# Steps at five stage joints of an eight-stage transformer kernel placed otherwise

**Trace summary.** The page is one execution under the profiler, slowest core; times in us unless marked ns, Lnnn a source line. Parts: engine busy times, 40 slices in busy tenths (PEclk is TensorE's granted clock), DMA queues, the critical chain, the costliest instruction groups (busy, mean ns, idle before and its releaser), DMA issues.

```text
span 607.7 us, 9241 instructions; the slowest of 8 cores (602.1 to 607.7 us)
## 1 busy us (share of the span) xinstructions
PE 486.4 (80%) x3418; PEld 414.2 (68%) x3418; DVE 444.9 (73%) x783; ACT 295.7 (49%) x535; POOL 175.6 (29%) x167
## 2 busy tenths in 40 slices
PE   3878999988899977687768769793788578997794
PEld 2778999877679865565567658683787454554694
DVE  3786889899448788998757849999656876664444
ACT  3453656545247745699847511000133366766431
POOL 0131121768203462445411266083002300000001
PEclk9898999989799997889899958898888799999897
DMA  8475420000001120132103200010000100200001
GB/s 240 138 230 181 123 79 28 14 15 15 13 1 42 59 83 13 62 95 62 40 1 89 83 0 1 27 53 26 1 26 19 52 27 5 76 1 1 0 2 36
DMA packets 12428, 31.23 MB, mean 51 GB/s; under 512 B 2400, under 2 KB 4832, under 8 KB 12000
## 3 DMA queue, kind: packets, MB, share of 16 engines
q1 hardware_dynamic: 10560, 25.27, 14.0%
q0 software_dynamic: 1536, 4.72, 2.4%
q10 hardware_dynamic: 288, 0.66, 0.4%
HBM read 27.75 MB, written 2.88 MB: 50 GB/s over the span
## 4 chain that ended last, share of the span: by engine, by line
PE 49%; DVE 27%; ACT 10%; issue 8%; DMA 3%; POOL 2%; DVEq 0%; POOLq 0%; ACTq 0%
PE banks L849 8%; DVE all_lut_buffers L563 4%; PE banks L867 4%; PE banks L2304 4%; PE banks L2335 3%; PE banks L2221 3%; ACT a_probs L1522 3%; PE banks L1437 3%; PE banks L2282 2%; PE banks L1409 2%; DVE all_x_all L720 2%; DVE a_big L1980 2%; PE banks L1365 2%; PE banks L1817 2%; PE banks L1392 2%
## 5 line engine op out<-in xcount | busy, mean ns | idle before, releaser
L584 POOL TENSOR_SCALAR all_lut_bit<-all_lut_buffers 128x384 uint8<-128x384 bf16 (+1 forms) x36 | 43.5, 1208 | 108.4 <-DVE all_lut_buffers L563 75.2
L541 ACT ACTIVATE all_lut_buffers<-all_lut_low_bit,all_lut,all_lut_steps 128x384 f32<-128x384 bf16 x96 | 66.1, 705 | 7.0 <-DVE all_lut_buffers L563 7.0
L563 DVE COPY_PREDICATED all_lut_buffers<-all_lut_bit,all_lut_buffers 128x384 f32<-128x384 uint8 x84 | 65.9, 784 | 3.2 <-ACT all_lut_buffers L541 2.0
L709 POOL TENSOR_TENSOR all_rstd<-all_mean_var,all_eps 128x2 f32<-128x2 f32 x16 | 3.3, 208 | 210.1 <-DVE all_mean_var L699 205.9
L1522 ACT ACTIVATE a_probs<-banks 128x1024 f32<-128x1024 f32 (+1 forms) x48 | 45.9, 956 | 17.6 <-PE banks L1409 13.4
L1605 DVE TENSOR_REDUCE a_q_pad<-banks 128x4 f32<-128x1024 f32 x32 | 38.6, 1221 | 12.4 <-PE banks L1392 12.2
L849 PE MATMUL banks<-all_xT,f_act 128*128 128x256 f32 x280 | 44.9, 291 | 2.9 <-DVE all_xT L759 2.9
L849 PE MATMUL banks<-all_xT,f_mul 128*128 128x256 f32 x280 | 43.4, 286 | 0.0
L849 PEld LDWEIGHTS banks<-all_xT,f_act 128*128 128x128 f32 x280 | 38.0, 194 | 4.1 <-DVE all_xT L759 3.8
L1392 PE MATMUL banks<-a_kT,a_qT 128*128 128x512 f32 x96 | 35.7, 445 | 6.1 <-DVE a_q_pad L1603 5.7
L867 PE MATMUL banks<-f_down,f_h 128*128 128x256 f32 (+2 forms) x184 | 31.5, 300 | 9.2 <-DVE f_h L921 9.2
(11 more groups left out here) (230 smaller groups left out, 1256.9 us busy)
## 6 DMA issues: line engine op xcount, KB each, us to landing
all_shared<-in_a_q SPq DMA_DIRECT2D x4, 512.0 KB, 10.7
a__26112_54<-in_a_out SPq DMA_DIRECT2D x3, 512.0 KB, 12.4
all_shared<-in_f_act SPq DMA_DIRECT2D x1, 1024.0 KB, 7.5
all_shared<-in_f_mul SPq DMA_DIRECT2D x1, 1024.0 KB, 10.3
all_shared<-in_f_down SPq DMA_DIRECT2D x1, 1024.0 KB, 13.0
a__26112_54<-in_f_act SPq DMA_DIRECT2D x2, 512.0 KB, 9.0
a__26112_54<-in_f_mul SPq DMA_DIRECT2D x2, 512.0 KB, 8.4
a__26112_54<-in_f_down SPq DMA_DIRECT2D x2, 512.0 KB, 4.2
```

The costliest lines, as they stand in the source:

```text
L541: self.nc.scalar.activation(self.leaf(c, v), self.low_bit[:, c % 2], ACT.Identity, scale=self.steps[:, v:v + 1], bias=self.lut[:, 2 * v:2 ...
L563: dve.copy_predicated(to, self.bit[:, c % 2, 3 - bit], of).then_inc(self.merged, 1)
L584: pool.tensor_scalar(to, of, self.THRESHOLDS[k], None, ALU.is_ge).then_inc(self.compared, 1)
```

**Starting point.**

- time, median of 3 runs (lowest, highest): 608.73 us (607.14, 611.59)
- the profiled execution: 609.5 us, span 607.7 us on the slowest core
- TensorE matmul, busy: 486.4 us, 80%
- VectorE, ScalarE, GpSimd, busy: 73%, 49%, 29%
- granted TensorE clock, mean of core 0: 0.921
- chain that ended last, by engine: PE 49%, DVE 27%, ACT 10%, issue 8%

**Task.**

```python
x = layernorm(x + L0_attn(x));  x = layernorm(x + L0_ffn(x))   # 16 query heads on one key head; Hadamard, silu
x = layernorm(x + L1_attn(x));  x = layernorm(x + L1_ffn(x))   # 16 causal heads of 16 with rope; ternary weights, silu
x = layernorm(x + L2_attn(x));  x = layernorm(x + L2_ffn(x))   # below; ternary weights, sigmoid
x = layernorm(x + L3_attn(x));  x = layernorm(x + L3_ffn(x))   # 32 heads of 8 on 8 key heads, rope; weights from a table, silu

def L2_attn(h_t):    # attends among the 16 heads of one token
    cq = h_t @ Wc + bc;  ckv = h_t @ Wckv + bckv
    q = concat(cq @ Wcq + bcq, rope(cq @ Wqr + bqr))      # 16 heads x (16 + 8)
    k = concat(ckv @ Wck + bck, rope(h_t @ Wkr + bkr))
    v = ckv @ Wv + bv
    scores = einsum('bsid,bsjd->bsij', q, k) * SCALER
    return einsum('bsij,bsjd->bsid', softmax(scores), v) @ Wo + bo

def L3_attn(x):      # L1_attn is alike, causal, with a key head for each query head
    q, k, v = rope(x @ wq.T), rope(x @ wk.T), x @ wv.T
    scores = einsum('bhqd,bhkd->bhqk', q, repeat(k)) / sqrt(8)
    return einsum('bhqk,bhkd->bhqd', softmax(scores), repeat(v)) @ wo.T

def ffn(x):          # all four up to scales and how the weights are made
    return (act(x @ W_act.T) * (x @ W_mul.T)) @ W_down.T
```

**Change tried.** Five places change the order of steps. Into a1 and a3 (`into_heads`): `clear` stands right behind the split of the first sequence. Into a2 (`into_tokens`) and in its schedule: the latents of the first sequence stand ahead of the last step of the feed-forward before, the rotation stands behind that stage's last normalisation, and `products` and `weighted` are cut into halves, of which the first products stand ahead of the turn of the second sequence. Into f2: turn, split, and first hidden product stand between the halves of the last weighted values. Into f3 and f1 (`from_heads`): `beside` stands behind `turn_out`; for f3 the first hidden product stands behind the last `divide`. And in a3 the transposed scores of the pairs after the last plain scores go to two homes by turns.

```diff
+    PAIRS_ALONE = PAIRS if causal else PAIRS - LAG + 1
+
+    def home_T(p):
+
+        return pS[1] if p >= PAIRS_ALONE and (p - PAIRS_ALONE) % 2 == 0 else pST
+
...
-            wait(pe, probs_ready, 1, p, 0)
+            home = home_T(p)
+            if p < PAIRS_ALONE:
+                wait(pe, probs_ready, 1, p, 0)
+            else:
+                pe.wait_ge(probs_ready, p - 1)
+            if p == PAIRS_ALONE:
+
+                pe.wait_ge(max_ready, PAIRS)
...
-                    last = pe.matmul(pST[:, t].rearrange("p (b q) -> p b q", b=2), alone(s, kv_block(b), j)[:, t * P:(t + 1) * P],
+                    last = pe.matmul(home[:, t].rearrange("p (b q) -> p b q", b=2), alone(s, kv_block(b), j)[:, t * P:(t + 1) * P],
...
-            nc.scalar.activation(probs[:, p % PROB_PAIRS], pST[:, :, 0:WIDTH], ACT.Exp, scale=scale).then_inc(probs_ready, 1)
+            nc.scalar.activation(probs[:, p % PROB_PAIRS], home_T(p)[:, :, 0:WIDTH], ACT.Exp, scale=scale).then_inc(probs_ready, 1)
...
-    leaves = {0: (oT_lo, 1), 1: (norm.z_ready, first_n + 1), 2: (max_ready, PAIRS), 3: (o_ready, OUTPUTS) if causal else (max_ready, PAIRS),
+    leaves = {0: (oT_lo, 1), 1: (norm.z_ready, first_n + 1), 2: (max_ready, PAIRS) if causal else (probs_ready, PAIRS), 3: (o_ready, OUTPUTS) if causal else (probs_ready, PAIRS),
...
-    schedule = [("set_up", 0), ("turn_x", 0), ("x_split", 0), ("bias_residual", 0), ("turn_x", 1), ("x_split", 1), ("latents", 0), ("latents", 1),
-                ("project", 0), ("rotate", 0), ("products", 0), ("project", 1), ("rotate", 1), ("bias_residual", 1), ("products", 1),
+    schedule = [("set_up", 0), ("turn_x", 0), ("x_split", 0), ("latents", 0), ("bias_residual", 0), ("project", 0), ("rotate", 0),
+                ("first_products", 0), ("turn_x", 1), ("x_split", 1), ("other_products", 0), ("latents", 1), ("some", 0),
+                ("project", 1), ("rotate", 1), ("bias_residual", 1), ("first_products", 1), ("other_products", 1), ("some", 1),
                 ("scores", 0), ("prepare", 0), ("shift", 0), ("exp", 0), ("scores", 1), ("weigh", 0), ("shift", 1), ("exp", 1),
...
+                ("first_weighted", 2), ("other_weighted", 2), ("values", 2), ("weigh", 3), ("normalise", 0), ("first_weighted", 3),
+                ("other_weighted", 3), ("values", 3), ("gather", 1), ("out", 1), ("measure", 1), ("normalise", 1)]
...
-        def products(n):
-
-            dve.wait_ge(kv_ready, n + 1)
+        def products(n, k):
+
+            if k == 0:
+                dve.wait_ge(kv_ready, n + 1)
...
     bring(order, heads, [("x_split", 0)], (ffn, "down", count - 3))
+    bring(order, heads, [("clear", 0)], (heads, "x_split", 0))
     bring(order, heads, [("sides", 0)], (ffn, "down", count - 2))
...
-    bring(order, ffn, [("hidden", 0), ("beside", 0)], (heads, *opening))
-    bring(order, ffn, [("hidden", 1), ("halves", 0), ("beside", 1)], (heads, "turn_out", 1))
+    bring(order, ffn, [("hidden", 0)], (heads, *opening))
+    bring(order, ffn, [("beside", 0), ("hidden", 1), ("halves", 0), ("beside", 1)], (heads, "turn_out", 1))
...
-    bring(order, tokens, [("bias_residual", 0), ("latents", 0)], (ffn, "measure", 1))
-    bring(order, tokens, [("project", 0), ("rotate", 0)], (tokens, "latents", 0))
+    bring(order, tokens, [("latents", 0)], (ffn, "down", count - 2))
+    bring(order, tokens, [("bias_residual", 0), ("project", 0)], (ffn, "measure", 1))
...
-        bring(order, f2, [("turn_x", 0), ("x_split", 0), ("hidden", 0), ("beside", 0)], (a2, "values", 3))
-        bring(order, f2, [("hidden", 1), ("halves", 0), ("beside", 1)], (a2, "out", 1))
+        bring(order, f2, [("turn_x", 0)], (a2, "normalise", 0))
+        bring(order, f2, [("x_split", 0)], (a2, "first_weighted", 3))
+        bring(order, f2, [("hidden", 0), ("beside", 0)], (a2, "other_weighted", 3))
+        bring(order, f2, [("hidden", 1), ("halves", 0), ("beside", 1)], (a2, "gather", 1))
         bring(order, f2, [("hidden", 2), ("halves", 1), ("down", 0), ("beside", 2)], (a2, "measure", 1))
         into_heads(order, f2, 12, a3)
-        from_heads(order, a3, f3, ("values", 15), ("values", 15), ("unstack", 7))
+        from_heads(order, a3, f3, ("values", 15), ("values", 15), ("divide", 7))
```

More of the change, by code:

```diff
@@ L1413, in scoresT @@
                     for n, (b, j) in enumerate(pair):
-                        last = pe.matmul(pST[:, n, at:at + end - start], alone(s, kv_block(b), j)[:, t * P:(t + 1) * P], qT[:, s, b, start:end],
+                        last = pe.matmul(home[:, n, at:at + end - start], alone(s, kv_block(b), j)[:, t * P:(t + 1) * P], qT[:, s, b, start:end],
                                          start=t == 0, stop=not causal, skip_group_check=True)
@@ L1417, in scoresT @@
                 for n in range(2):
-                    diagonal = pST[:, n, 0:3 * P].rearrange("p (b q) -> p b q", q=P)[:, 0:3:2]
+                    diagonal = home[:, n, 0:3 * P].rearrange("p (b q) -> p b q", q=P)[:, 0:3:2]
                     last = add_mask(diagonal, consts["mask_kq"])
@@ L1695, in token_stage @@
     xT = turned_x.xT
-    schedule = [("set_up", 0), ("turn_x", 0), ("x_split", 0), ("bias_residual", 0), ("turn_x", 1), ("x_split", 1), ("latents", 0), ("latents", 1),
-                ("project", 0), ("rotate", 0), ("products", 0), ("project", 1), ("rotate", 1), ("bias_residual", 1), ("products", 1),
+    schedule = [("set_up", 0), ("turn_x", 0), ("x_split", 0), ("latents", 0), ("bias_residual", 0), ("project", 0), ("rotate", 0),
+                ("first_products", 0), ("turn_x", 1), ("x_split", 1), ("other_products", 0), ("latents", 1), ("some", 0),
+                ("project", 1), ("rotate", 1), ("bias_residual", 1), ("first_products", 1), ("other_products", 1), ("some", 1),
                 ("scores", 0), ("prepare", 0), ("shift", 0), ("exp", 0), ("scores", 1), ("weigh", 0), ("shift", 1), ("exp", 1),
[L1700 to L1703, removed]
+                ("first_weighted", 0), ("other_weighted", 0), ("values", 0), ("weigh", 1), ("project", 2), ("first_weighted", 1), ("other_weighted", 1),
+                ("values", 1), ("prepare", 1), ("rotate", 2), ("first_products", 2), ("other_products", 2), ("some", 2), ("gather", 0), ("project", 3),
+                ("rotate", 3), ("first_products", 3), ("other_products", 3), ("some", 3), ("scores", 2), ("out", 0), ("scores", 3),
+                ("prepare", 2), ("shift", 2), ("exp", 2), ("weigh", 2), ("measure", 0), ("shift", 3), ("exp", 3), ("prepare", 3),
+                ("first_weighted", 2), ("other_weighted", 2), ("values", 2), ("weigh", 3), ("normalise", 0), ("first_weighted", 3),
+                ("other_weighted", 3), ("values", 3), ("gather", 1), ("out", 1), ("measure", 1), ("normalise", 1)]
     lat = m_.sb("lat", [P, 2, SEQS, TOK], F32R)
@@ L1924, in rotate, with add_some @@
                               ALU.mult).then_inc(turned_parts, 1)
-        def products(n):
-            dve.wait_ge(kv_ready, n + 1)
+        def products(n, k):
+            if k == 0:
+                dve.wait_ge(kv_ready, n + 1)
             k_plain = pB[n % 2][:, 0:Q_COLS].rearrange("p (h d) -> p d h", d=nope)
             q = q_plain[:, n % 2].rearrange("p h d -> p d h")
[L1931 to L1938, removed]
+            wait(dve, score_used, 2, n, k + 1 - SCORE_RING)
+            wait(dve, some_ready, 1, n, 0)
+            dims = slice(CHUNK * k, CHUNK * (k + 1))
+            to = score_prod[:, (2 * n + k) % SCORE_RING].rearrange("p d (i j) -> p d i j", i=heads)
+            dve.tensor_tensor(to, k_plain[:, dims].unsqueeze(2).to_broadcast([P, CHUNK, heads, heads]),
+                              q[:, dims].unsqueeze(3).to_broadcast([P, CHUNK, heads, heads]), ALU.mult).then_inc(score_made, 1)
+        def add_some(n):
             dve.wait_ge(score_made, 2 * n + 2)
@@ L1969, in weigh, with weighted, first_weighted, other_weighted @@
                               ALU.mult).then_inc(shares_ready, 1)
-        def weighted(n):
-            dve.wait_ge(shares_ready, n + 1)
+        def weighted(n, k):
+            if k == 0:
+                dve.wait_ge(shares_ready, n + 1)
             v = pB[n % 2][:, Q_COLS:2 * Q_COLS].rearrange("p (j d) -> p j d", d=nope)
             p = shares[:, n % 2].rearrange("p i j -> p j i")
[L1976 to L1981, removed]
+            wait(dve, value_used, 2, n, k - 1)
+            others = slice(CHUNK * k, CHUNK * (k + 1))
+            to = value_prod[:, k].rearrange("p j (i d) -> p j i d", i=heads)
+            dve.tensor_tensor(to, v[:, others].unsqueeze(2).to_broadcast([P, CHUNK, heads, nope]),
+                              p[:, others].unsqueeze(3).to_broadcast([P, CHUNK, heads, nope]), ALU.mult).then_inc(value_made, 1)
+        def first_weighted(n):
+            weighted(n, 0)
+        def other_weighted(n):
+            weighted(n, 1)
+        def first_products(n):
+            products(n, 0)
+        def other_products(n):
+            products(n, 1)
```

(5 more changed lines are left out.)

**Outcome.** Run time went down by 2.7%.

The changed kernel takes 591.19 us (median of 4 runs, 590.21 to 594.87), the one before 608.13 us in the same comparison. The ratio is 0.9726, with a 95% interval of 0.9690 to 0.9761: 2.7% faster, 17 us.

A forecast was written before the change was run, and what follows sets the result against it. It took the joints between stages to be bound by a serial chain (normalise, turn, split, first products) and each engine's step order; 7 + 4 + 2.5 + 4.5 = 18 us gave 590.7, with some loss 593, range 586 to 602.

The forecast's parts named there:

- some 2.3 us of loss: First causal attention: its chain of table look-ups need not move with the rest, so 593 us instead of 590.7.
- The memset beside the normalisation: Key clearing, two joints: GpSimd's memset holds up VectorE's normalisations; moved earlier, about 3.5 us back at each, 7 us.
- The token attention: Its first products (4.47 us) fill the gap behind the first rotation, and earlier latents advance the projection: 4 of 6.3 us.
- Into the token attention's feed-forward: Early turn moves its hidden product about 4 us forward from behind all values, but delays the last values: 2.5 us.
- the second home: Last attention: with two homes, transposed scores need not wait for the exponential before; the last three pairs save 2 us.
- the order: Last attention: dividing ahead of the weight split, no first hidden activation between, brings a transpose some 2.5 us sooner.

**Why the forecast of 593 us held, and which of its terms did not.**

The forecast was 593 us: 18 us that four pieces of the change were to give, less some 2.3 us of loss. The kernel took 591.19 us, 16.9 us less than before. The time is given back at four joints, each measured as the time between one layer norm's statistics and the next, over the cores' medians: 6.1 us where the memset of the key copies left the side of VectorE's normalisation (the largest part and the main cause), 4.7 us at the joint from the token attention into its feed-forward, 4.5 us at the joint from the last attention into its feed-forward, and 1.2 us net at the joint into the token attention. That the sum came so close is partly luck: one term was 2.8 us too large, another 2.2 us too small, and the loss was looked for in another place.

1. **The memset beside the normalisation, forecast 7 us, measured 6.1.** The forecast read a 5.14 us and a 4.70 us normalisation, which ends as GpSimd's 3.51 us memset ends, as VectorE being held up. That is what it was. With this one move alone in the kernel before, the time fell by a ratio of 0.9888 and the two intervals by 6.4 us. And with a memset put back at the old place, into a room for which nobody waited until many us later, the normalisations grew to 4.29 and 4.70 us, and the two intervals gave back 3.2 us and, on cores of like clock, 3.5 us. The memset's new place costs nothing that shows: beside it, VectorE's two-tensor work keeps its 0.42 us and its split of the turned rows its 0.69 us.

   The Trainium skill says the same under "SBUF — State Buffer", section "Who interferes with whom": the two engines share a port pair, a tensor-and-scalar operation of VectorE can take it and then contends with GpSimd for whole instructions, while an operation on two tensors in SBUF does not contend with a GpSimd instruction that only writes. The traces agree: 4.70 us against 1.26 for the first kind, 0.42 us for the second.

   Not all of it is gone. At the joint into the causal attention (a1) the pair of normalisations still takes 1.69 us beside a GpSimd sum of 1.41 us; a pair elsewhere in the same trace, with GpSimd idle, takes 0.73 us.

   The forecast had 3.5 us for each joint. VectorE got 3.45 us back at the joint into a1, but that interval only 2.72; it also holds the table look-ups that the forecast named as the likely loss. Whether they took the 0.7 us was not tried. At the joint into the last attention the median fell by 3.36 us; by cores without a second fall of the clock it is 83.80 to 83.92 us now (four cores) against 87.33 to 87.83 before (seven), so at least 3.4 us.

2. **The token attention, forecast 4 us, measured 1.2.** The step that failed is that the products of q and k on VectorE were taken for what the stage waits for. They did come sooner: they started 11.38 us after the statistics ahead of them before the change and 3.53 us after them now. But the stage gained only 2.0 us, of which 0.8 were paid in the interval ahead by the latents that moved into it. This part of the stage goes by TensorE: second latents, projection, first scores, with the granted clock at 0.50 through 354 to 362 us. The first scores start as the last projection ends, in both kernels (365.29 for an end at 365.35 before, 362.18 for 362.24 now). What the stage gained is that the second latents start sooner, 6.46 us after the statistics on every core against 8.18 to 9.07 before. The rows show why: the second sequence's normalisation no longer stands behind the rotation in VectorE's queue, and starts 1.41 us after the statistics against 4.40 to 5.30. The early products even held the latents up, for the split of the second sequence stood behind them in that queue: with the split ahead of the products the stage took another 1.5 us less (64.31 us), with products that started 1.8 us later. On cores of like clock 0.4 to 1.0 us of that is left; the rest goes with a higher granted clock.

3. **Into the token attention's feed-forward, forecast 2.5 us, measured 4.7.** The forecast counted how much sooner the first hidden product comes (about 4 us, and so it was: 19.0 us after the statistics ahead of it before, 15.0 now), less a delay of the last values. It was the wrong instruction to count by. What the following interval hangs on is the last statistics of the token attention, which feed the second half of the feed-forward. The way to them, as medians of the cores, has four parts:
   - The last values come 2.2 us later, as the hidden product stands ahead of them: the delay that the forecast expected.
   - Their copy on ScalarE follows them after 0.04 us. Before, it came after 3.37 us, behind the turn's cast, a table load and the hidden activation in ScalarE's queue: 3.3 us less.
   - The output product takes 1.69 us at a granted clock of 1.00. Before, it took 2.67 us at 0.50 to 0.59, behind a wait of TensorE for the values: 1.0 us less.
   - The addition that begins the statistics follows the output product after 0.04 us. Before, it came after 2.62 us, behind the multiply and the halves of the second hidden product in VectorE's queue: 2.6 us less.

   Only the last part was tried by itself: with the second hidden product put back behind the output product, the addition came 2.08 us after it and the interval lost 2.0 of its 4.7 us. The other parts are read from the rows.

4. **Into the last feed-forward, forecast 2 us for the second home and 2.5 us for the order, measured 1.2 and 2.9, and 4.5 us together in this interval.** With one home for the transposed scores the last six exponentials span 11.80 us, with two 10.57; 0.8 of these 1.2 us fall into the interval. The order gives 2.9 us by the last division, which no longer stands behind a 0.96 us weight split and a hidden multiply on VectorE: from the last exponential to the last transpose of the output it took 8.56 us before and 5.67 after. The last 0.85 us were not forecast: the work behind that transpose ran at a granted clock of 0.75 to 0.76 before, where TensorE had just waited 2.75 us for the division, and runs at 1.00 now. That the wait is what lowered the clock was not tried apart.

The loss that was seen is not the one that was named: 0.5 us in the first interval of the feed-forward ahead of the token attention, on the four cores where the granted clock fell to 0.74 to 0.84 there. The 0.7 us at the start of the kernel lie within the scatter of the cores. The intervals are medians and the time is that of the slowest core, so their sum of 15.5 us and the 16.9 us of the time need not agree to a microsecond.

**What to carry to other kernels.**

An instruction that takes several times as long as its twins elsewhere in the trace may be held up by a neighbour: look at what the other engine runs in the same microseconds, and try moving that, even if nobody waits for it. When work is moved into a gap, ask first what ends the stage: a gap on an engine that isn't the chain is no gain by itself, and what fills it delays the steps behind it in that engine's queue. For the gain of an overlap, follow the step that feeds the next interval (here a statistics step), and look in each engine's queue on the way to it for what stands ahead, rather than at the matmul that was moved.

**What the hardware showed that was not expected.**

TensorE's granted clock decided some microseconds of a stage from one core to the next. In the kernel with the second hidden product put back, one stretch of the same program took 87.94 us on core 2 and 83.97 us on core 3, and the rows differ in the clock: in the 24 us behind the joint, where TensorE had waited for the normalisation and the split, core 2 had 0.79, 0.75 and 0.61, core 3 0.57, 1.00 and 1.00, as means between the half level (1.2 GHz) and the full level (2.4 GHz). The instructions are the same in both, and the clock is the one difference that these rows show; no run set it apart. In the changed kernel the same stretch took 83.80 to 85.03 us on all eight cores, with the second hidden product put back 87.94 or 87.95 us on five. So an edit at one joint came with 4 us in a stage that it doesn't touch. The table by intervals, core by core, shows that where the time alone would blame the edit's own joint.
